# Feed-forward block: another order of the first matmul steps, five PSUM banks for the turned rows, a later bias addition

### What does this kernel compute?

```python
def _layer_norm(x, scale, offset):
    mu = jnp.mean(x, axis=-1, keepdims=True)
    var = jnp.var(x, axis=-1, keepdims=True)
    return (x - mu) * jax.lax.rsqrt(var + LN_EPS) * scale + offset
...
h = _layer_norm(x, ln_mlp_scale, ln_mlp_offset)
h = jax.nn.gelu(h @ w_fc1 + b_fc1, approximate=False) @ w_fc2 + b_fc2
return x + h
```

### Which lines change?

The tiles and halves are taken in another order: first the first half of tiles 0 to 3, then the second half of tiles 0 to 3, then both halves of each tile from 4 on. Step 0 waits for four batches' turned rows. The rows are turned into banks R1 to R5 in rotation, while the steps keep R6 and R7. The split first weights have four buffers where they had two, and the raw second weights have two where they had three. The statistics of batches 4 to 7 and their rows come in VectorE's queue behind the turned rows of batches 0 to 3, and their transposes lie between the first steps in TensorE's. GpSimd adds the bias to X only once all rows are turned (`rows_lo` = 8).

```diff
...
     HL = HB * L
-    WAYS = 3
+    WAYS = 2
+    AHEAD = 4
+    ORDER = [(t, half) for half in range(2) for t in range(AHEAD)] + [(t, half) for t in range(AHEAD, FT) for half in range(2)]
     with ExitStack() as ctx:
...
         w1_raw = sb("w1_raw", [P, 2, DC, 2 * P])
-        w1_h, w1_l = (sb(n, [P, 2, DC, P], F32R) for n in ("w1_h", "w1_l"))
+        w1_h, w1_l = (sb(n, [P, AHEAD, DC, P], F32R) for n in ("w1_h", "w1_l"))
         w2_raw = sb("w2_raw", [P, WAYS, D])
...
+        def row_bank(b):
+            return R[1 + b % 5]
         (norm_landed, b2_landed, b1_landed, b1_turned, b1_made, power_made, stat_made, moment_made, var_ready, rstd_ready,
...
             pool.wait_ge(b2_landed, 16)
+            pool.wait_ge(rows_lo, B)
             for b in range(B):
...
                 act.wait_ge(w1_landed[t // 2 % 2], 16 * (t // 4) + 16)
-                if t >= 2:
-                    act.wait_ge(fc1_ready, 2 * t - 2)
+                if t >= AHEAD:
+                    act.wait_ge(fc1_ready, ORDER.index((t - AHEAD, 1)) + 1)
                 half = slice(t % 2 * P, t % 2 * P + P)
-                act.activation(w1_h[:, t % 2], w1_raw[:, t // 2 % 2, :, half], ACT.Copy).then_inc(w1_hi, 1)
+                act.activation(w1_h[:, t % AHEAD], w1_raw[:, t // 2 % 2, :, half], ACT.Copy).then_inc(w1_hi, 1)
...
                 act.wait_ge(rows_turned, b + 1)
-                act.activation(in_h[:, b], A[b % 2][:, 0:DC * L].rearrange("p (c l) -> p c l", c=DC), ACT.Copy)\
+                act.activation(in_h[:, b], row_bank(b)[:, 0:DC * L].rearrange("p (c l) -> p c l", c=DC), ACT.Copy)\
                    .then_inc(rows_hi, 1)
-            def gelu(t, half):
-                k = 2 * t + half
+            def gelu(k):
+                t, half = ORDER[k]
                 act.wait_ge(fc1_ready, k + 1)
...
                     act.wait_ge(g_lo, k - 1)
-                act.activation(g[:, half, :], A[half][:, 0:HL], ACT.Gelu, bias=b1[:, t:t + 1]).then_inc(gelu_done, 1)
+                act.activation(g[:, k % 2, :], A[k % 2][:, 0:HL], ACT.Gelu, bias=b1[:, t:t + 1]).then_inc(gelu_done, 1)
                 act.wait_ge(gelu_done, k + 1)
-                act.activation(g_h[:, t, half, :], g[:, half, :], ACT.Copy).then_inc(g_hi, 1)
+                act.activation(g_h[:, t, half, :], g[:, k % 2, :], ACT.Copy).then_inc(g_hi, 1)
...
             split_w1(0)
-            split_w1(1)
-            for b in range(B):
+            for b in range(HB):
                 turned(b)
+                if b == 1:
+                    split_w1(1)
+            split_w1(2)
             act.wait_ge(b1_made, 1)
-            for t in range(FT):
-                gelu(t, 0)
-                gelu(t, 1)
-                if t + 2 < FT:
-                    split_w1(t + 2)
-                elif t + 1 < FT:
+            gelu(0)
+            for b in range(HB, B):
+                turned(b)
+                if b == HB:
+                    split_w1(3)
+                if b == HB + 1:
+                    gelu(1)
+                if b == HB + 2:
+                    gelu(2)
+            for k in range(3, len(ORDER)):
+                gelu(k)
+                t, half = ORDER[k]
+                if half == 0:
+                    continue
+                if t + AHEAD < FT:
+                    split_w1(t + AHEAD)
+                elif t == FT - AHEAD:
                     split_w2(0)
+                elif t == FT - AHEAD + 1:
                     split_w2(1)
...
                 pe.wait_ge(rows_made, b + 1)
-                if b >= 2:
-                    pe.wait_ge(rows_lo, b - 1)
+                if b >= 5:
+                    pe.wait_ge(rows_lo, b - 4)
                 for c in range(DC):
-                    last = pe.transpose(A[b % 2][:, c * L:(c + 1) * L], rows[:, b % 2, c * P:(c + 1) * P],
+                    last = pe.transpose(row_bank(b)[:, c * L:(c + 1) * L], rows[:, b % 2, c * P:(c + 1) * P],
                                         ident[0:L, 0:L])
...
-            def first(t, half):
-                k = 2 * t + half
+            def first(k):
+                t, half = ORDER[k]
                 pe.wait_ge(w1_lo, t + 1)
-                if k < 2:
-                    pe.wait_ge(rows_lo, B)
-                else:
+                if half == 0 or t < AHEAD:
+                    pe.wait_ge(rows_lo, HB * half + HB)
+                if k >= 2:
                     pe.wait_ge(gelu_done, k - 1)
                 four = slice(half * HB, half * HB + HB)
-                terms = [(l[:, t % 2, c, :], r[:, four, c, :]) for c in range(DC)
+                terms = [(l[:, t % AHEAD, c, :], r[:, four, c, :]) for c in range(DC)
                          for l, r in ((w1_l, in_h), (w1_h, in_l), (w1_h, in_h))]
                 for m, (l, r) in enumerate(terms):
-                    mm = pe.matmul(A[half][:, 0:HL], l, r, start=m == 0, stop=m == len(terms) - 1)
+                    mm = pe.matmul(A[k % 2][:, 0:HL], l, r, start=m == 0, stop=m == len(terms) - 1)
                 mm.then_inc(fc1_ready, 1)
...
             pe.transpose(R_b1[:, 0:FT], b1_rows[:], ident[0:FT, 0:FT]).then_inc(b1_turned, 1)
-            for b in range(B):
+            for b in range(HB):
                 turn(b)
-            for t in range(FT):
-                first(t, 0)
-                first(t, 1)
+            first(0)
+            first(1)
+            turn(4)
+            turn(5)
+            first(2)
+            turn(6)
+            turn(7)
+            for k in range(3, len(ORDER)):
+                first(k)
             pe.wait_ge(b1_made, 1)
...
                 vec.wait_ge(rows_hi, b + 1)
-                vec.tensor_tensor(in_l[:, b], A[b % 2][:, 0:DC * L].rearrange("p (c l) -> p c l", c=DC), in_h[:, b],
+                vec.tensor_tensor(in_l[:, b], row_bank(b)[:, 0:DC * L].rearrange("p (c l) -> p c l", c=DC), in_h[:, b],
                                   ALU.subtract).then_inc(rows_lo, 1)
...
                 half = slice(t % 2 * P, t % 2 * P + P)
-                vec.tensor_tensor(w1_l[:, t % 2], w1_raw[:, t // 2 % 2, :, half], w1_h[:, t % 2], ALU.subtract)\
+                vec.tensor_tensor(w1_l[:, t % AHEAD], w1_raw[:, t // 2 % 2, :, half], w1_h[:, t % AHEAD], ALU.subtract)\
                    .then_inc(w1_lo, 1)
...
-            def low(t, half):
-                k = 2 * t + half
+            def low(k):
+                t, half = ORDER[k]
                 vec.wait_ge(g_hi, k + 1)
-                vec.tensor_tensor(g_l[:, t, half, :], g[:, half, :], g_h[:, t, half, :], ALU.subtract).then_inc(g_lo, 1)
+                vec.tensor_tensor(g_l[:, t, half, :], g[:, k % 2, :], g_h[:, t, half, :], ALU.subtract).then_inc(g_lo, 1)
...
             row(1)
+            split_w1(0)
+            turned(0)
+            row(2)
+            turned(1)
+            row(3)
+            split_w1(1)
+            turned(2)
+            turned(3)
             statistics(1)
-            split_w1(0)
-            split_w1(1)
-            for b in range(B):
-                turned(b)
-                if b + 2 < B:
-                    row(b + 2)
-            for t in range(FT):
-                low(t, 0)
-                low(t, 1)
-                if t + 2 < FT:
-                    split_w1(t + 2)
-                elif t + 1 < FT:
+            split_w1(2)
+            row(4)
+            row(5)
+            low(0)
+            turned(4)
+            row(6)
+            split_w1(3)
+            turned(5)
+            row(7)
+            low(1)
+            turned(6)
+            low(2)
+            turned(7)
+            for k in range(3, len(ORDER)):
+                low(k)
+                t, half = ORDER[k]
+                if half == 0:
+                    continue
+                if t + AHEAD < FT:
+                    split_w1(t + AHEAD)
+                elif t == FT - AHEAD:
                     split_w2(0)
+                elif t == FT - AHEAD + 1:
                     split_w2(1)
```

### Where does the old version spend its time?

The page is one execution under the profiler, slowest core; times in us unless marked ns, Lnnn a source line. Parts: engine busy times, 40 slices in busy tenths (PEclk is TensorE's granted clock), DMA queues, the critical chain, the costliest instruction groups (busy, mean ns, idle before and its releaser), DMA issues. The chain is left out here.

```text
span 3183.2 us, 51012 instructions
## 1 busy us (share of the span) xinstructions
PE 2968.0 (93%) x17957; PEld 2721.6 (85%) x17957; DVE 1737.2 (55%) x4283; ACT 1663.9 (52%) x4137; POOL 1163.6 (37%) x987
## 2 busy tenths in 40 slices
PE   4899999997799979899999999999999999999599
PEld 3888888896688868899999999879999999999587
DVE  5789888886366664444444444554444444444531
ACT  3788888886255543444444444325445444454250
POOL 3133332332444212444444445422445454453200
PEclk7999999998799989999999999999999999999799
DMA  6333334322656547534434344356344343342111
GB/s 174 101 108 104 107 94 117 109 87 71 198 176 183 156 138 201 137 91 101 126 96 120 89 105 121 94 155 168 101 102 119 99 111 102 96 105 66 32 54 56
DMA packets 334282, 363.70 MB, mean 114 GB/s; under 512 B 197916, under 2 KB 257480, under 8 KB 334032
## 3 DMA queue, kind: packets, MB, share of 16 engines
q1 hardware_dynamic: 334032, 360.45, 41.8%
HBM read 274.45 MB, written 85.93 MB: 113 GB/s over the span
## 5 line engine op out<-in xcount | busy, mean ns | idle before, releaser
L2465 DVE TENSOR_TENSOR wide_pc_l<-wide_C,wide_pc_h 128x448 fp32r<-128x448 f32 x256 | 159.8, 625 | 382.1 <-ACT wide_pc_h L2113 382.1
L2253 PE MATMUL wide_A<-wide_ctx_h,wide_wk_l 128*128 128x376 f32 x1024 | 346.0, 338 | 1.0 <-POOL wide_ctx_l L2007 1.0
L2253 PE MATMUL wide_A<-wide_ctx_l,wide_wk_h 128*128 128x376 f32 x1024 | 343.6, 336 | 0.0
L2439 DVE SCALAR_TENSOR_TENSOR wide_k_l<-wide_A,wide_vecs,wide_k_h 128x375 fp32r<-128x375 f32 x256 | 155.5, 608 | 344.5 <-ACT wide_k_h L2082 344.5
L2253 PE MATMUL wide_A<-wide_ctx_h,wide_wk_h 128*128 128x376 f32 x1024 | 343.4, 335 | 0.0
L891 DVE CUSTOM_DVE_ANT_0 gqa_probs<-gqa_S,gqa_mask 112x375 f32<-112x375 f32 x512 | 278.8, 545 | 96.1 <-PE gqa_S L711 94.7
L521 ACT ACTIVATE gqa_probs<-gqa_probs,gqa_neg_max 112x375 f32<-112x375 f32 x512 | 311.2, 608 | 13.4 <-DVE gqa_neg_max L891 13.4
L2082 ACT ACTIVATE wide_k_h<-wide_A,wide_vecs 128x375 fp32r<-128x375 f32 x256 | 146.8, 573 | 295.5 <-PE wide_A L2253 292.6
L2239 PE MATMUL wide_C<-wide_pt_h,wide_nat_l 125*128 125x448 f32 x768 | 286.4, 373 | 14.3 <-DVE wide_pc_l L2465 11.6
L510 ACT ACTIVATE gqa_pt_h<-gqa_T 125x336 fp32r<-125x336 f32 x512 | 230.8, 451 | 103.5 <-PE gqa_T L719 102.0
L2239 PE MATMUL wide_C<-wide_pt_h,wide_nat_h 125*128 125x448 f32 x768 | 282.9, 368 | 0.0
(11 more groups left out here) (400 smaller groups left out, 8336.4 us busy)
## 6 DMA issues: line engine op xcount, KB each, us to landing
wide_ctx_raw<-ctx_transposed SPq DMA_DIRECT2D x64, 752.0 KB, 7.2
wide_nat_raw<-in_ctx SPq DMA_DIRECT2D x64, 750.0 KB
wide_q<-wide_queries SPq DMA_DIRECT2D x64, 448.0 KB, 13.2
mha_k_s<-mha_keys SPq DMA_DIRECT2D x96, 188.0 KB, 3.1
wide_queries<-wide_pt_h SPq DMA_DIRECT2D x64, 224.0 KB, 2.5
wide_queries<-wide_pt_l SPq DMA_DIRECT2D x64, 224.0 KB, 3.1
wide_o<-wide_appended SPq DMA_DIRECT2D x64, 224.0 KB, 6.3
gqa_q_s<-gqa_queries SPq DMA_DIRECT2D x128, 84.0 KB
```

What stands on the lines that cost most here:

```text
L2253: last = pe.matmul(A[t % 2][:, 0:KEYS], l[:, c, cols], r[:, c, :], start=c == 0 and k == 0, stop=c == DC - 1 and k == 2)
L2439: vec.scalar_tensor_tensor(k_l[:, t, 0:S], A[t % 2][:, 0:S], vecs[:, n // LAYER, c:c + 1], k_h[:, t, 0:S], ALU.add, ALU.subtract).then_inc ...
L2465: vec.tensor_tensor(w_pc_l[:, c, :, cols], C[c % 2][:, 0:4 * L].rearrange("p (j l) -> p j l", j=4), w_pc_h[:, c, :, cols], ALU.subtract).t ...
```

### What were the times without the change?

| | |
|---|---|
| time, median of 3 runs | 3185.59 us (3182.71 to 3185.71) |
| time of the profiled execution | 3185.44 us |
| its span | 3183.2 us |
| mean granted TensorE clock | 0.968 |
| TensorE busy | 2968.0 us, 93% |
| VectorE busy | 1737.2 us, 55% |
| ScalarE busy | 1663.9 us, 52% |
| GpSimd busy | 1163.6 us, 37% |
| first DMA issue of the feed-forward block | at 2977.58 us |
| first matmul of the 32 steps | at 3009.38 us |
| first matmul of the second product | at 3089.91 us |

### What was expected?

VectorE's row-making was taken to bound the feed-forward start. Step 4 was to begin at 2992.8 + 4.6 + 3 x 2.45 + 4 + 0.6 = 3009.3 against 3021.3, 12 us less: 3174 us, range 3170.5 to 3179.

### What happened to the run time?

The edit hardly moved the run time (-0.39%).

| | before | after |
|---|---|---|
| median | 3187.22 us (12 runs, 3182.69 to 3192.42) | 3175.40 us (12 runs, 3166.63 to 3184.26) |
| time of the profiled execution | 3185.44 us | 3181.96 us |
| its span | 3183.2 us | 3179.8 us |
| feed-forward, first DMA issue to end of span | 205.6 us | 193.5 us |
| step 0 of the first product, from that issue | 31.8 us | 15.5 us |

The ratio of the times is 0.9961, with a 95% interval of 0.995 to 0.9972: the change made the kernel 0.4% faster, 11.8 us by the medians. The twelve executions of one kernel lie up to 17.6 us apart, so a single span says little about a change of 12 us; the profiled one after ended only 3.4 us earlier than that of before. The feed-forward block begins at 2977.58 us in the profile before and at 2986.30 us after, although nothing ahead of it was changed.

What follows compares the result with a forecast made beforehand.

Steps and rivals of the forecast that it cites:

- VectorE's row-making bounds the start: Feed-forward start: TensorE's first step waits for VectorE's eight batches until 3009.38 us; after the change released at 2992.8, 16.6 us earlier.
- the rows are cheap: Before step 0: two more rows at 0.67 + 0.75 us plus issue, 2.9 together, as GpSimd's addition comes later.
- step 0 would again run at half clock: First feed-forward product: step 0 takes 4.6 us at half clock, the other steps 2.45 us each.
- transposes of batches 4 to 7 at 4 us: Between the first steps: transposes of 4 to 7 take about 4 us of TensorE's time.
- a wait of 0.6 us for row 7: Before step 3: row 7, made at about 3006 us, holds the step up by some 0.6 us.
- the strongest danger: Steps 0 to 3 and beyond: half clock for say eight steps, 15 us more, about 3189 us; held unlikely.
- nothing changes behind the first steps: From step 4: ScalarE and VectorE work fits 2.45 us per step, additions fall in slack, two second-weight buffers suffice.

### Why the time fell by 12 us

The main cause, some 7 of the 12 us, is that TensorE's first step no longer waits for the rows of all eight batches. It starts 15.5 us into the feed-forward block instead of 31.8, with four batches' rows, and the other four are made while it works. With the new order alone, GpSimd's additions left where they were in its queue, the 32 steps ended 7.3 us earlier than before (at 105.0 us into the block instead of 112.3). The second cause, some 5 us, is that VectorE no longer shares with GpSimd while it makes rows: with the later additions alone the steps ended 5.6 us earlier (106.7). Together they give 12.4 us (99.9), nearly the sum of 12.9; the new order by itself already takes the rows of batches 2 and 3 out from beside the additions. The block shrank by 12.1 us (205.6 to 193.5) and the kernel by 11.8 (3187.22 to 3175.40). The third part of the change, five banks for turned rows, carries nothing: with two banks the steps ended at 99.9 us all the same.

TensorE starts 16.3 us earlier and ends its steps only 12.4 us earlier. The other 3.9 us are given back between steps 1 and 3: transposes of batches 4 to 7 now lie there, about 2 us, and a wait of 1.98 us for row 7.

Point by point:

- The prediction said that VectorE's row-making bounds the start and that step 0 would be released at 15.2 us into the block, by four subtractions, two weight splits and two more rows at their uncontended durations. It started at 15.5; the 0.3 us are the landing of the normalization's vectors (5.06 us instead of 4.82) and a small rest. Right.
- It said that the rows are cheap because GpSimd's additions come later. Right in the changed kernel, 0.67 and 0.75 us for each row's two operations. It took the price of contention from the first operation alone, though (1.44 us instead of 0.67). With the additions put back under the new order both operations rose for rows 4 to 6, to as much as 1.77 and 1.67 us, and the steps ended 5.1 us later. The Trainium skill (SBUF — State Buffer, "SBUF: two separate sides") says that VectorE and GpSimd have one port pair in common, which is an exclusive lock for a whole instruction, and that a VectorE operation with two SBUF inputs takes part in it against a GpSimd operation that reads SBUF. The trace agrees: 0.7 us of its own and about 1.1 for a GpSimd addition (four in 4.39 us with VectorE idle, in the trace of a kernel that starts with the first half of two tiles instead of four) make 1.8, near the 1.67 to 1.77 measured, and the subtraction that reads PSUM stayed at 0.61. One subtraction with two SBUF inputs stayed at 0.61 too, and there the addition beside it took 2.25 us.
- It said that step 0 would again run at half clock and the later steps at full clock. The granted clock was 0.50 in the first 4.6 us after the first matmul, 0.94 in the 2.8 us behind them, then 1.00, and steps 0 and 1 took 7.34 us against the 7.05 forecast. Right within 0.3 us. The Trainium skill (TensorE: Matmul & The Clock Gate, "What's actually happening") says that a gate passes 1.2 or 2.4 GHz by how busy the array has been; the rows at 0.50 and 1.00 agree.
- Two terms of its sum failed, those between the first steps: transposes of batches 4 to 7 at 4 us, and a wait of 0.6 us for row 7. At full clock four transposes took 0.60 us and less, not the 1.0 of half clock which I had used, so those of the four batches add up to about 2; and TensorE, there sooner, waited 1.98 us for row 7. The sum stayed near all the same: from step 0 to step 3 I had 4.6 + 2 x 2.45 + 4 + 0.6 = 14.1 us, and the trace has 13.65 (3001.77 to 3015.42). That is not luck alone. What sets the start of step 3 is when VectorE has made row 7; the prediction put that at about 3006 in the times of the trace before, 28.4 us into the block, and it was 28.5. Whatever the transposes ahead of it save, the wait takes back.
- It named as the strongest danger a clock that stays at half through the waits between the first steps. It did not come in this kernel: with step 2 between the transposes TensorE was busy 3.74 of 5.70 us, at clock 1.00, and nearly the same (3.75 of 5.70, at 1.00) in the kernel with two banks. With the first half of two tiles taken ahead instead of four, TensorE was busy 1.97 of 5.70 us in that place, the clock fell to 0.50, and the next step took 4.4 us instead of 2.45. Where the additions were left early, the stretch between steps 1 and 2 stood at 0.50 too, at its end. Each of these two falls was seen in one trace, and as the last section shows, the same code can keep the clock in one trace and lose it in another; so the danger is real, but how often it comes is open.
- It said that nothing changes behind the first steps. The steps from 3 on took 2.44 us each and the second product 89.19 us, as before, with two buffers of raw second weights instead of three and with GpSimd's additions beside the subtractions. Right.

The forecast was 3174 us, 11.6 below the 3185.59 that it started from; measured were 3175.4, 11.8 below the 3187.22 of the twelve runs. The ratio's interval allows a gain of 9 to 16 us, so the whole kernel's time confirms the size only roughly; the division into 7 and 5 us rests on one trace of each kernel.

### What carries over to other kernels?

When a dense engine waits for the last of several like pieces, let it start with the part of its work that needs only the first of them, and count how many steps are needed to cover the making of the rest: here four tiles ahead covered all but 2 us, and with two the steps ended 7.4 us later. Fill such a stretch with real work rather than with short helpers like transposes: in the trace with two tiles ahead a thinly used TensorE lost its clock and paid 2 us more for the next step. A side job of GpSimd that reads SBUF belongs where VectorE has slack, not beside VectorE's operations with two SBUF inputs on the critical path: moving eight additions was worth 5.1 us with the new order and 5.6 without it, and cost one wait instruction.

### What did the runs show of the hardware?

The start of the block wanders between traces though the code ahead of it is the same (2975.45 to 2986.30 us in six of them), and a part of that is the clock. At the end of the attention stage TensorE waits 2.6 us and then runs 24 matmuls of 512 columns. The timeline of the kernel with the later additions alone:

```profile
2972.76 0.48 PE L2239 MATMUL wide_T<-wide_wo_h,wide_o_l 128*112 128x512 f32 x1 [2.63 <-DVE wide_o_l L2485]
2973.08 0.40 PE L2239 MATMUL wide_T<-wide_wo_l,wide_o_h 128*112 128x512 f32 x1
2973.32 0.39 PE L2239 MATMUL wide_T<-wide_wo_h,wide_o_h 128*112 128x512 f32 x1
```

and that of the kernel after:

```profile
2976.73 0.77 PE L2239 MATMUL wide_T<-wide_wo_h,wide_o_l 128*112 128x512 f32 x1 [2.64 <-DVE wide_o_l L2485]
2977.30 0.63 PE L2239 MATMUL wide_T<-wide_wo_l,wide_o_h 128*112 128x512 f32 x1
2977.73 0.63 PE L2239 MATMUL wide_T<-wide_wo_h,wide_o_h 128*112 128x512 f32 x1
```

TensorE ran at full clock ahead of the wait in both. The same wait kept the clock in one trace and lost it in the other (1.00 and 0.50 in the 3.3 us behind it); the matmuls then follow each other in 0.43 us instead of 0.23, and from the first of them to the block's start it is 9.6 us instead of 6.8. Three of the six traces show the one and three the other. It doesn't go with the change: the kernel before, the later additions alone and the new order alone kept the clock, and the last of these has the changed kernel's order. What decides it was not tried. The 2.7 us between the two are a quarter of the 10.9 us by which the starts differ; where the rest arises was not looked at.
